# Attention scores as one plain float32 product each, with a second query group ahead of the probabilities' transposes

## The chip, the cores and the metric

One core of a Trainium2 chip runs the whole program. The metric is the device time of one execution in microseconds (us). PE is TensorE, DVE VectorE, ACT ScalarE, POOL GpSimd, SP the SyncE queue that starts most DMAs.

## What is computed

A transformer layer over x of 2 x 2048 tokens with 512 features: cross attention to 77 context tokens (16 heads of 32 features), then a feed forward layer with fake quantization. Cut to what matters:

```python
q = layernorm(x) @ Wq.T + bq ; k = ctx @ Wk.T + bk ; v = ctx @ Wv.T + bv      # 16 heads of 32
attn = softmax(q @ k.T * 32 ** -0.5)                                         # 77 keys
x = x + (attn @ v) @ Wo.T + bo
xn = layernorm(x)
sx = sigmoid(clip_x) * max(abs(xn)) / 127        # one scale over all tokens
h = silu(xq @ Wgate_q.T) * (xq @ Wup_q.T)        # xq: xn rounded to multiples of sx; weights per row
sh = sigmoid(clip_down) * max(abs(h)) / 127      # again one scale
x = x + hq @ Wdown_q.T
```

The two maxima over everything cut the kernel into three stages: attention, gate and up products, down product. Only the first is touched here.

## The kernel before, in words

The attention stage walks over 8 tiles of 512 tokens (TILES), each of 4 subtiles of 128 (SUBS, index k). Tiles 0 and 1 and the last two are written out, 2 to 5 are a hardware loop over pairs; `par` is t % 2. The text numbers a step as (k, hf), where half hf = 0, 1 has eight heads (an octet).

Large products use split operands: a number is kept as a "lead" in fp32r (ACT copies with rounding) and a "trail", the rest (DVE subtracts), and a product is lead x lead + trail x lead + lead x trail, three fp32r matmuls. q_proj (L1527), o_proj (L1626) and, before the change, scores (L1560) are made so.

For tile t the engines do:
- scores(t, k, hf), PE, L1560: for each of two feature groups g three products, each as two 64-row matmuls r of 154 columns (2 heads x 77 keys, placed block-diagonally in `kbd`), into two PSUM banks. The stationary operand is q's 128 tokens.
- neg_max (DVE, L1023) over each head's keys, exps (ACT, L714; eight instructions a half), inv_sum (DVE, L1029 and L1039), octet (POOL, L573 and L579: probabilities times 1/sum).
- p_T(t, n), PE, L1595, n = 0 to 9 ("T"): the probabilities' transposes, five to an octet, in banks 2 + n % 4. pT_copy0 (ACT, L725) or, for n in COPY1, pT_copy1 (DVE, L1048) empties them. attn ("A", L1612 and L1616) multiplies an octet by v, o_lead (ACT, L743) and o_trail (DVE, L1052) split its result, o_proj (L1626) multiplies by Wo and x1 (DVE, L1058) adds the residual, with its bias (res_bias, POOL, L585).
- For the next tile: x_T (PE, L1507), x_lead and x_trail (L696, L1007), q_proj ("Q", L1527) in banks g % 2, q_lead (ACT, L702) and q_trail (DVE, L1013). For the tile after it: ln1_stats, ln1_mean (DVE), ln1 and ln1_out (POOL, L545, L563).
- For the tile before: ln2_stats, ln2_mean, which gives neg_mean (DVE, L1072), abs_dev (ACT, L736) and ln2_max (DVE, L1084). abs_dev(k) writes one buffer, `dev`, that ln2_max(k - 1) must have read.
- Feed forward weights, one job of rows u = 0, 1 twice a tile: w_max and w_inv (DVE, L929 to L945), w_round (POOL, L537), w_whole (ACT, L670), then an SP transpose and the next load.

The order on each in-order engine is written out by hand. The first half of a tile runs over k: scores, o_proj(t - 1, k) and x_T(t + 1, k) on PE; x_lead and exps on ACT; neg_max, inv_sum, x_trail, x1, ln1_stats and w_max on DVE. The order on PE is scores(0, 0), x_T(0), scores(0, 1), o_proj(0), scores(1, 0), o_proj(1), x_T(1), scores(1, 1), scores(2, 0), o_proj(2), x_T(2), scores(2, 1), scores(3, 0), x_T(3), o_proj(3), scores(3, 1). x_T(3) waits for the exponentials (2, 0), whose bank it takes. The second half follows the list SECOND_HALF on PE, ACT and DVE alike, with other steps hung on its items (LN2_AT, w_whole, ln1_mean). "O" is the first half of o_proj(t, 0), for which all of the next tile's queries must have been copied. T0 waits for the probabilities of (3, 0), T9 for T5's copy, A1 for copies 5 to 9.

Ahead of tile 0 stand K's projection (k_proj, L1471, plain float32), V's (v_proj, L1482), the split of Wq and Wo and the placing of keys. Tile 0 has its halves in another order (octet by octet), and on POOL it does ln1(2), ln1_out(2), then w_round(0, 1), then res_bias. The last tile has an order of its own.

```python
SECOND_HALF = [("Q", 0), ("T", 0), ("T", 1), ("T", 2), ("T", 3), ("Q", 1), ("T", 4), ("Q", 2), ("A", 0),
               ("Q", 3), ("T", 5), ("T", 6), ("T", 7), ("T", 8), ("T", 9), ("O", 0), ("A", 1)]
COPY1 = (1, 3, 6)
LN2_AT = {("T", 3): "M", ("T", 4): "01", ("Q", 2): "23", ("A", 0): "R"}
```

Of the kernel before, what the change touches and what calls it, by code (L numbers as in the profile page):

```python
# [33 lines left out]
P = 128  # L34
B, N, C = 2, 2048, 512
# [3 lines left out]
TILE = 512  # L39
# [23 lines left out]
SECOND_HALF = [("Q", 0), ("T", 0), ("T", 1), ("T", 2), ("T", 3), ("Q", 1), ("T", 4), ("Q", 2), ("A", 0),  # L63
# [25 lines left out]
    xT=KT, x_lead=KT, x_trail=KT, q_proj=KT, q_lead=KT, q_trail=KT,  # L89
# [10 lines left out]
def build(nc, x, ctxT, WqT, WkT, WvT, WoT, bq, bk, bv, bo, clip_x, clip_down, w_gu, w_down, out):  # L100
# [8 lines left out]
    with top:  # L109
# [51 lines left out]
        qT = sb(s1, "qT", [P, 2, KT, TILE], F32R)  # L161
# [3 lines left out]
        kbd = sb(s1, "kbd", [P, B, 2, KT, HK], F32R)  # L165
# [5 lines left out]
        dev = sb(s1, "dev", [P, C], F32)  # L171
# [52 lines left out]
        def dev_of(t, k):  # L224


            if not isinstance(t, int) or t < TILES - 2:
                return dev[:, :]
            return dev_last[:, t % 2, k, :]
# [5 lines left out]
        def k_placed(g):  # L235
            return pr[:, 2 + g // 2, g % 2 * B * HK:(g % 2 + 1) * B * HK].rearrange("p (b n) -> p b n", b=B)
# [277 lines left out]
        def _(pool):  # L514
# [147 lines left out]
        def _(act):  # L662
# [82 lines left out]
            def tile(t, par, first):  # L745
# [11 lines left out]
                for s in SECOND_HALF:  # L757
                    if s[0] == "Q":
                        q_lead(t + 1, s[1])
# [39 lines left out]
            for g in range(KT):  # L799
                k_lead(g)  # L800
            q_lead(0, 0)
            q_lead(0, 1)
            wo_lead()
            q_lead(0, 2)
            exps(0, 0, 0)
            exps(0, 1, 0)
            q_lead(0, 3)
# [92 lines left out]
        def _(dve):  # L900
# [55 lines left out]
            def k_place(g):  # L956
# [6 lines left out]
                for b in range(B):  # L963
                    ins = dve.scalar_tensor_tensor(
                        k_placed(g)[:, b, :].rearrange("p (e n) -> p e n", e=2),
# [3 lines left out]

            def k_trail(g):  # L970

                dve.wait_ge(sem("k_lead"), g + 1)
                dve.tensor_tensor(kbd[:, :, 1, g, :], k_placed(g), kbd[:, :, 0, g, :].bitcast(F32), ALU.subtract)\
                   .then_inc(sem("k_trail"), 1)

# [33 lines left out]

            def q_trail(t, g):  # L1010
                after(dve, "q_lead", t, g)
                q = q_of(t)
                done(dve.scalar_tensor_tensor(q[:, 1, g, :], ps[:, g % 2, :], bqk[:, 0, g:g + 1],  # L1013
                                              q[:, 0, g, :].bitcast(F32), ALU.add, ALU.subtract), "q_trail")
# [104 lines left out]
            def tile(t, par, nth2, first):  # L1119
                if begins(t):  # L1120
                    first_half()
                for k in range(0 if begins(t) else SUBS):
# [6 lines left out]
                    if k >= 2:  # L1129
                        w_max(t, 0, [k - 2])  # L1130
# [3 lines left out]
                    if nth2 is not None:  # L1134
                        ln1_stats(t + 2, par, nth2, k)
                    inv_sum(t, k, 0)
                if not begins(t):
                    w_max(t, 1, [0, 1])
                    inv_sum(t, SUBS - 1, 1)
                    w_inv(t, 0)  # L1140
                    w_inv(t, 1)
                for s in SECOND_HALF:
                    if s[0] == "Q":
                        q_trail(t + 1, s[1])
# [9 lines left out]
                    if s == ("Q", 1) and begins(t):  # L1154
                        wo_trail()
                        w_max(t, 1, [0, 1])
                        w_inv(t, 1)
# [88 lines left out]
            for g in range(KT):  # L1246
                k_trail(g)
            for k in range(SUBS):
                ln1_stats(1, 1, 1, k)
            q_trail(0, 0)  # L1250
            ln1_mean(1)
            q_trail(0, 1)
# [3 lines left out]
            q_trail(0, 2)  # L1256
# [3 lines left out]
            q_trail(0, 3)  # L1260
# [201 lines left out]
        def _(pe):  # L1462
# [33 lines left out]
            def x_T(t, par, k):  # L1496
# [7 lines left out]
                else:  # L1504
                    after(pe, "q_trail", t - 1, 3 if isinstance(t, int) and t == 1 else 2)
# [4 lines left out]
            def q_proj(t, g):  # L1510
# [6 lines left out]
                else:  # L1517
                    after(pe, "q_trail", t, g - 2)
# [12 lines left out]
            def scores(t, par, k, hf):  # L1531
                if begins(t):
                    pe.wait_ge(sem("k_trail"), KT)
                    after(pe, "q_trail", t, KT - 1 if hf else 1)
                    if nth_half(t, k, hf) >= len(FIRST_PAIRS):
                        after(pe, "exps", t, nth_half(t, k, hf) - len(FIRST_PAIRS))
                elif ends(t):
                    n = nth_half(t, k, hf)
                    if n == 0:
                        after(pe, "q_trail", t)  # L1540
# [12 lines left out]
                else:  # L1553
                    after(pe, "q_trail", t)
# [346 lines left out]
```

## Time and profile before

| | us |
|---|---|
| median of 3 runs (lowest to highest) | 630.26 (629.58 to 633.8) |
| the profiled execution, its own time | 626.86 |
| its span | 625.1 |
| attention stage in it | 0 to about 376 |
| gate and up products | about 380 to 536 |
| down product and output | about 539 to 625 |

The profile is of one execution. Busy time is the time in which an engine had an instruction of its own under way; an idle time in brackets stands before the instruction, with what ended it. Matmuls are pipelined: the last record of a group ends after the next group has started, so the step from start to start says what a group cost. A row of the timeline merges neighbouring instructions of a line. A plain float32 matmul leaves two records, an fp32r one leaves one (its type is shown as f32 too). PEclk is the granted share of TensorE's full 2.4 GHz.

### The profile page before, as it was taken

The numbers are of one execution on the slowest core, as the hardware profiler recorded it, in microseconds if no ns is written. First come the engines' busy times: TensorE is split into PE (matmuls) and PEld (weight loads), VectorE is DVE, ScalarE is ACT, GpSimd is POOL, SyncE is SP. The second block draws the span as 40 slices with busy tenths as digits, with TensorE's granted clock in tenths as the row PEclk, the third lists the DMA queues.
The fourth block names the chain that finished last, engine by engine and source line by source line (L and its number), as shares of the span: only waits on it lengthen the run. The fifth ranks groups of instructions, "written<-read, shape, count | busy, mean of one in ns | idle before, by whom it ended". The sixth has DMA issues, their size and how long they took to land. (4 is left out here: it accounts for less than half of the span.)

```text
span 625.1 us, 11177 instructions
## 1 busy us (share of the span) xinstructions
PE 588.0 (94%) x3568; PEld 362.9 (58%) x3568; DVE 505.5 (81%) x1042; ACT 392.0 (63%) x1095; POOL 249.1 (40%) x296
## 2 busy tenths in 40 slices
PE   7999799989989999999998998999999999998996
PEld 4757476677776766767766655444444444443442
DVE  6989298698695895986965896999999988886986
ACT  2584495786777867967868746455554453699600
POOL 4247958659578587586635740000000000000110
PEclk9999899999999999999999999999999999999999
DMA  8804303522533335117137215331223144289757
GB/s 297 322 2 139 101 2 136 149 95 107 124 135 87 85 134 135 49 52 195 68 118 202 90 24 175 101 97 38 86 84 101 34 138 189 78 327 245 128 93 183
DMA packets 50800, 77.27 MB, mean 124 GB/s; under 512 B 35251, under 2 KB 36275, under 8 KB 45504
## 3 DMA queue, kind: packets, MB, share of 16 engines
q1 hardware_dynamic: 49536, 69.09, 34.1%
q0 software_dynamic: 1216, 7.61, 6.5%
q8 instruction: 22, 0.36, 0.2%
q14 instruction: 26, 0.21, 0.1%
HBM read 45.83 MB, written 22.55 MB: 109 GB/s over the span
## 5 line engine op out<-in xcount | busy, mean ns | idle before, releaser
L1823 PE MATMUL ps<-xqT,wguT 128*128 128x512 bf16 x680 | 148.1, 379 | 0.8 <-DVE x1in L1373 0.6
L714 ACT ACTIVATE pr<-ps,nmx 128x77 f32<-128x77 f32 x512 | 135.7, 378 | 14.4 <-DVE nmx L1023 13.8
L1823 PEld LDWEIGHTS ps<-xqT,wguT 128*128 128x128 bf16 x680 | 65.6, 98 | 82.9 <-DVE hs L1373 4.5
L871 ACT ACTIVATE sg<-ps,sgu_x 128x512 f32<-128x512 f32 x88 | 60.3, 687 | 75.6 <-PE ps L1823 71.7
L1626 PE MATMUL ps<-wo,oT 128*128 128x512 f32 x384 | 98.9, 403 | 2.3 <-DVE oT L1052 1.2
L655 POOL DMA_DIRECT2D out<-x1in x7 | 6.5, 923 | 229.5 <-DVE x1in L1437 229.5
L1527 PE MATMUL ps<-xT,wq 128*128 128x512 f32 x384 | 96.0, 399 | 1.4 <-DVE oT L1013 1.1
L1527 PEld LDWEIGHTS ps<-xT,wq 128*128 128x128 f32 x384 | 69.7, 188 | 22.2 <-issue 5.9
L1626 PEld LDWEIGHTS ps<-wo,oT 128*128 128x128 f32 x384 | 69.0, 188 | 20.2 <-issue 3.2
L579 POOL TENSOR_TENSOR pr<-pr,inv 128x512 f32<-128x512 f32 x64 | 67.4, 1053 | 5.0
L1861 PE MATMUL ps<-wdT,wguT 128*128 128x512 bf16 x308 | 67.2, 379 | 1.8 <-DVE wguT L1426 1.7
L573 POOL TENSOR_TENSOR tails<-pr,inv 128x52 f32<-128x52 f32 x128 | 33.0, 279 | 78.1 <-DVE inv L1039 78.1
L1373 DVE SCALAR_TENSOR_TENSOR hs<-ps,sgu_x,sg 128x512 f32 (+1 forms) x66 | 49.3, 747 | 10.2 <-ACT sg L871 8.5
L714 ACT ACTIVATION_READ_ACCUMULATOR pr<-ps,nmx 128x1 f32 x224 | 52.9, 241 | 0.0
L1861 PEld LDWEIGHTS ps<-wdT,wguT 128*128 128x128 bf16 x308 | 29.8, 98 | 39.2 <-DVE wguT L1426 3.2
L1023 DVE TENSOR_REDUCE nmx<-ps 128x8 f32<-128x616 f32 x64 | 49.6, 780 | 3.5 <-PE ps L1560 2.8
L563 POOL TENSOR_SCALAR xin<-xin,mv,rstd 128x512 f32<-128x512 f32 x24 | 51.2, 2139 | 0.7
L1560 PEld LDWEIGHTS ps<-kbd,qT 64*128 64x128 f32 x672 | 40.9, 188 | 17.0 <-issue 14.4
L890 ACT ACTIVATE hs<-hs,cst (+3 forms) x39 | 48.1, 1325 | 4.0 <-DVE cst L1402 4.0
L1052 DVE TENSOR_TENSOR oT<-ps,oT 128x512 fp32r<-128x512 f32 x32 | 20.6, 684 | 36.5 <-ACT oT L743 36.5
L1560 PE MATMUL ps<-kbd,qT 64*128 64x154 f32 x672 | 47.5, 281 | 1.4 <-ACT pr L714 1.4
L585 POOL TENSOR_TENSOR res<-res,wdT 128x2048 f32<-128x2048 f32 x8 | 36.5, 4566 | 23.3 <-DMA res<-x 23.3
(142 smaller groups left out, 895.7 us busy)
## 6 DMA issues: line engine op xcount, KB each, us to landing
res<-x SPq DMA_DIRECT2D x8, 1024.0 KB, 5.4
out<-res SPq DMA_DIRECT2D x8, 1024.0 KB, 4.4
x1in<-out SPq DMA_DIRECT2D x8, 1024.0 KB, 5.1
xin<-x SPq DMA_DIRECT2D x7, 1024.0 KB, 6.5
out<-x1in POOLq DMA_DIRECT2D x7, 1024.0 KB, 8.0
stage<-w_gu SPq DMA_DIRECT2D x11, 512.0 KB, 3.5
h_dram<-x1in SPq DMA_DIRECT2D x22, 256.0 KB, 2.0
hs<-h_dram SPq DMA_DIRECT2D x2, 2816.0 KB, 11.5
```

The lines of the kernel that those rows point to most:

```text
L563: done(pool.tensor_scalar(row, row, mv1[:, k, 0:1], rstd1[:, k:k + 1], ALU.subtract, ALU.mult), "ln1_out")
L579: done(pool.tensor_tensor(rows, raw[:, :, 0:SPLIT], heads.unsqueeze(2).to_broadcast([P, 2 * GH, SPLIT]), ALU.mult), "probs")
L714: m = act.activation(pr[:, k, h * KEYS:(h + 1) * KEYS], src, ACT.Exp, bias=nmx[:, k, at:at + 1], scale=-1.0, **sums)
L871: done(act.activation(sg[:, n % 2, :], ps[:, 2 * GU_BANK[n], :], ACT.Silu, scale=sgu_x[:, it:it + 1]), "silu")
L890: ins = act.activation(blk, blk, ACT.Identity, bias=col(MAGIC), scale=col(INVH))
L1023: done(dve.tensor_reduce(nmx[:, k, heads], src, AX.X, ALU.min), "neg_max")
L1373: done(dve.scalar_tensor_tensor(dst, ps[:, 2 * GU_BANK[n] + 1, :], sgu_x[:, IT + it:IT + it + 1], sg[:, n % 2, :], ALU.mult, ALU.mult), "h")
L1527: m = pe.matmul(ps[:, g % 2, :], wq[:, a, k, g * P:(g + 1) * P], xT[:, b, k, :], start=(n == 0), stop=(n == len(steps) - 1))
L1560: m = pe.matmul(ps[:, s_bank(t, k, hf) + r, g % 2 * HK:(g % 2 + 1) * HK], q_of(t)[rows, a, g, k * P:(k + 1) * P], kbd[rows, par, b, g, :], ...
L1626: m = pe.matmul(o_bank(t, k), oT[:, a, g, k * P:(k + 1) * P], wo[:, b, g, :], start=(g == 0 and s == 0), stop=(g == KT - 1 and s == 2))
L1823: m = pe.matmul(ps[:, 2 * GU_BANK[n] + part, :], wguT[:, k, part * I + it * P:part * I + (it + 1) * P], xqT[:, par, k, :], start=(k == 0), ...
L1861: mm = pe.matmul(ps[:, 4 * par + k, :], hq[:, par, j, k * P:(k + 1) * P], wdT[:, j, :], start=(j == 0), stop=(j == IT - 1))
```

## The change

Scores take queries and keys as plain float32: one product instead of three. So k_lead, k_trail and q_trail are gone, q_lead becomes q_out, writes unsplit queries, and has two buffers (one a tile parity), so that it waits for the scores of two tiles ago. `kbd` holds unsplit keys and k_place writes it directly. The space is used for two `dev` buffers: abs_dev(k) waits for ln2_max(k - 2). In SECOND_HALF, Q1 stands before T0. w_whole(t, 0) is hung on Q2 instead of Q1, w_whole(t, 1) on O0 instead of T8. On DVE w_max(t, 0) leaves the first half's k = 2, 3 and stands behind it, and at k = 3 ln1_stats moves behind inv_sum(3, 0). In tile 0 w_max and w_inv stand ahead of the second half, and POOL rounds the weights before ln1(2).

```diff
-SECOND_HALF = [("Q", 0), ("T", 0), ("T", 1), ("T", 2), ("T", 3), ("Q", 1), ("T", 4), ("Q", 2), ("A", 0),
+SECOND_HALF = [("Q", 0), ("Q", 1), ("T", 0), ("T", 1), ("T", 2), ("T", 3), ("T", 4), ("Q", 2), ("A", 0),
                ("Q", 3), ("T", 5), ("T", 6), ("T", 7), ("T", 8), ("T", 9), ("O", 0), ("A", 1)]
...
-        qT = sb(s1, "qT", [P, 2, KT, TILE], F32R)
+        qT = sb(s1, "qT", [P, 2, KT, TILE], F32)
...
-        kbd = sb(s1, "kbd", [P, B, 2, KT, HK], F32R)
+        kbd = sb(s1, "kbd", [P, B, KT, HK], F32)
+        dev = sb(s1, "dev", [P, 2, C], F32)
...
@@ POOL, tile 0
                 if begins(t):
+                    w_round(t, 1)
                     ln1(t + 2)
                     ln1_out(t + 2, par)
-                    w_round(t, 1)
                     res_bias(par, nth)
@@ ACT
-            def k_lead(g):
-                act.wait_ge(sem("k_placed"), g + 1)
-                act.activation(kbd[:, :, 0, g, :], k_placed(g), ACT.Copy).then_inc(sem("k_lead"), 1)
-            def q_lead(t, g):
+            def q_out(t, par, g):
                 after(act, "q_proj", t, g)
-                if not (isinstance(t, int) and t == 1):
-                    after(act, "scores", t - 1)
-                done(act.activation(q_of(t)[:, 0, g, :], ps[:, g % 2, :], ACT.Identity, bias=bqk[:, 0, g:g + 1]), "q_lead")
+                after(act, "scores", t - 2)
+                done(act.activation(qT[:, par, g, :], ps[:, g % 2, :], ACT.Identity, bias=bqk[:, 0, g:g + 1]), "q_out")
...
-                elif k:
-                    after(act, "ln2_max", t, k - 1)
+                elif k >= 2:
+                    after(act, "ln2_max", t, k - 2)
                 else:
-                    after(act, "ln2_max", t - 1)
+                    after(act, "ln2_max", t - 1, k + 2)
...
-                    if s == ("Q", 1) and not first:
+                    if s == ("Q", 2) and not first:
                         w_whole(t, 0)
-                    if s == ("T", 8):
+                    if s == ("O", 0):
                         w_whole(t, 1)
@@ DVE
-            def k_trail(g):
-            def q_trail(t, g):
...
                 if begins(t):
                     first_half()
+                    w_max(t, 1, [0, 1])
+                    w_inv(t, 1)
                 for k in range(0 if begins(t) else SUBS):
...
                     x1(t - 1, 1 - par, k)
-                    if k >= 2:
-                        w_max(t, 0, [k - 2])
                     neg_max(t, k, 1)
                     if k < SUBS - 1:
                         x_trail(t + 1, k)
-                    if nth2 is not None:
-                        ln1_stats(t + 2, par, nth2, k)
+                        if nth2 is not None:
+                            ln1_stats(t + 2, par, nth2, k)
                     inv_sum(t, k, 0)
                 if not begins(t):
+                    if nth2 is not None:
+                        ln1_stats(t + 2, par, nth2, SUBS - 1)
+                    w_max(t, 0, [0, 1])
                     w_max(t, 1, [0, 1])
                     inv_sum(t, SUBS - 1, 1)
                     w_inv(t, 0)
                     w_inv(t, 1)
                 for s in SECOND_HALF:
-                    if s[0] == "Q":
-                        q_trail(t + 1, s[1])
@@ PE, scores
                 for g in (2 * hf, 2 * hf + 1):
-                    for s, (a, b) in enumerate(((0, 0), (1, 0), (0, 1))):
-                        for r in range(2):
-                            rows = slice(P // 2 * r, P // 2 * (r + 1))
-                            m = pe.matmul(ps[:, s_bank(t, k, hf) + r, g % 2 * HK:(g % 2 + 1) * HK],
-                                          q_of(t)[rows, a, g, k * P:(k + 1) * P], kbd[rows, par, b, g, :],
-                                          start=(s == 0), stop=(s == 2))
+                    for r in range(2):
+                        rows = slice(P // 2 * r, P // 2 * (r + 1))
+                        m = pe.matmul(ps[:, s_bank(t, k, hf) + r, g % 2 * HK:(g % 2 + 1) * HK],
+                                      qT[rows, par, g, k * P:(k + 1) * P], kbd[rows, par, g, :],
+                                      start=True, stop=True)
```

Elsewhere waits for "q_trail" become waits for "q_out", and those for "k_trail" waits for "k_placed". In tile 0 wo_trail on DVE moves from Q1 to T4.

## Rows read from the trace of the kernel before

**Rows 1.** The page's first part: busy us, share of the span, instructions, by engine
```profile
PE 588.0 (94%) x3568; PEld 362.9 (58%) x3568; DVE 505.5 (81%) x1042; ACT 392.0 (63%) x1095; POOL 249.1 (40%) x296
```

**Rows 2.** Busy time by stretch (PE, PEld, DVE, ACT, POOL, PEclk, DMA share, GB/s)
```profile
64.00:73.70 9.70, 5.96 (x39) 2.48 (x36) 1.02 (x2) 2.85 (x5) 9.70 (x6) 0.85 0.20 52
...
244.61:287.17 42.56, 40.63 (x297) 30.32 (x289) 33.76 (x78) 32.44 (x121) 30.04 (x36) 1.00 0.31 87
```

**Rows 3.** List of waits, 0 to 376 us: us in total, times, longest
```profile
PE ps L1595 <- POOL pr L579: 6.9, 6, 1.2
```

**Rows 4.** Groups of PE's weight loads: busy us, mean ns, then idle before
```profile
L1560 PEld LDWEIGHTS ps<-kbd,qT 64*128 64x128 f32 x672 | 40.9, 188 | 17.0 <-issue 14.4 <-ACT pr L714 2.7
```

**Rows 5.** Timeline of PE, the tile from 244.61 to 287.17 (start, us, line)
```profile
244.61 0.90 PE L1560 MATMUL ps<-kbd,qT 64*128 64x154 f32 x12
245.44 0.66 PE L1507 MATMUL ps<-ident,xin 128*128 128x128 f32 x4
...
252.73 1.57 PE L1560 MATMUL ps<-kbd,qT 64*128 64x154 f32 x24
...
259.75 0.66 PE L1507 MATMUL ps<-ident,xin 128*128 128x128 f32 x4 [0.54 <-ACT pr L714]
...
263.94 3.02 PE L1527 MATMUL ps<-xT,wq 128*128 128x512 f32 x12
268.15 1.97 PE L1595 MATMUL ps<-ident,pr 128*128 128x128 f32 x16 [1.20 <-POOL pr L579]
269.87 2.99 PE L1527 MATMUL ps<-xT,wq 128*128 128x512 f32 x12
272.70 0.60 PE L1595 MATMUL ps<-ident,tails 128*128 128x128 f32 x4
...
283.40 1.63 PE L1626 MATMUL ps<-wo,oT 128*128 128x512 f32 x6
...
287.17 0.90 PE L1560 MATMUL ps<-kbd,qT 64*128 64x154 f32 x12
```

**Rows 6.** Timeline of PE: K's projection, and attention's first octet in tile 3
```profile
13.41 4.37 PE L1471 MATMUL ps<-pr,kv_raw 128*128 128x154 f32 x32
...
190.64 1.13 PE L1612 MATMUL ps<-pT,v_sb 64*128 64x512 f32 x4
191.70 1.09 PE L1616 MATMUL ps<-pT,v_sb 64*32 64x512 f32 x16
```

**Rows 7.** Timelines of PE, ACT and POOL before and in tile 0
```profile
24.63 3.01 PE L1527 MATMUL ps<-xT,wq 128*128 128x512 f32 x12 [1.06 <-DVE oT L1013]
...
70.24 1.59 PE L1612 MATMUL ps<-pT,v_sb 64*128 64x512 f32 x4 [3.75 <-ACT pT L725]
71.76 1.96 PE L1616 MATMUL ps<-pT,v_sb 64*32 64x512 f32 x16
73.65 1.14 PE L1560 MATMUL ps<-kbd,qT 64*128 64x154 f32 x12
...
68.36 1.15 ACT L670 ACTIVATE stage<-stage,cst 128x1024 bf16<-128x1024 f32 x1 [3.01 <-POOL stage L537]
...
57.20 9.79 POOL L563 TENSOR_SCALAR xin<-xin,mv,rstd 128x512 f32<-128x512 f32 x4
...
68.30 9.02 POOL L585 TENSOR_TENSOR res<-res,wdT 128x2048 f32<-128x2048 f32 x2
```

**Rows 8.** Timelines of ACT and DVE in tiles 4 and 5
```profile
204.72 0.60 ACT L696 ACTIVATE xT<-ps 128x512 fp32r<-128x512 f32 x1 [1.65 <-issue]
...
257.13 0.33 ACT L714 ACTIVATE pr<-ps,nmx 128x77 f32<-128x77 f32 x1 [0.40 <-DVE nmx L1023]
...
265.70 1.84 ACT L714 ACTIVATE pr<-ps,nmx 128x77 f32<-128x77 f32 x8 [0.83 <-DVE nmx L1023]
...
274.70 0.21 DVE L1072 TENSOR_SCALAR neg_mean<-mvt 128x4 f32<-128x4 f32 x1
...
276.54 0.72 ACT L736 ACTIVATE dev<-res,neg_mean 128x512 f32<-128x512 f32 x1 [0.81 <-DVE amax L1084]
```

More of the change, by code:

```diff
@@ L88 @@
     ln1_stats=SUBS, ln1_mean=SUBS, ln1_var=1, ln1_rstd=1, ln1_out=SUBS,
-    xT=KT, x_lead=KT, x_trail=KT, q_proj=KT, q_lead=KT, q_trail=KT,
+    xT=KT, x_lead=KT, x_trail=KT, q_proj=KT, q_out=KT,
     scores=2 * SUBS, neg_max=2 * SUBS, exps=2 * SUBS, row_sum=SUBS, inv_sum=2 * SUBS, tails=2 * SUBS, probs=2 * SUBS,
@@ L164, in build @@
         wo = sb(s1, "wo", [P, 2, KT, C], F32R)
-        kbd = sb(s1, "kbd", [P, B, 2, KT, HK], F32R)
+        kbd = sb(s1, "kbd", [P, B, KT, HK], F32)
+        dev = sb(s1, "dev", [P, 2, C], F32)
+        sb(s1, "free_by_kbd", [P, B * KT * HK - 2 * C], F32)
         v_sb = sb(s1, "v_sb", [P, B, C], F32)
@@ L170, in build @@
         pT = sb(s1, "pT", [P, CHUNKS, TILE], F32)
-        dev = sb(s1, "dev", [P, C], F32)
+        sb(s1, "free_by_dev", [P, C], F32)
         neg_mean = sb(s1, "neg_mean", [P, SUBS], F32)
@@ L227, in dev_of @@
             if not isinstance(t, int) or t < TILES - 2:
-                return dev[:, :]
+                return dev[:, k % 2, :]
             return dev_last[:, t % 2, k, :]
@@ L758, in tile @@
                     if s[0] == "Q":
-                        q_lead(t + 1, s[1])
+                        q_out(t + 1, 1 - par, s[1])
                     if s[0] == "T" and s[1] not in COPY1:
                         pT_copy0(t, s[1])
-                    if s == ("Q", 1) and not first:
+                    if s == ("Q", 2) and not first:
                         w_whole(t, 0)
-                    if s == ("T", 8):
+                    if s == ("O", 0):
                         w_whole(t, 1)
@@ L798, in _ @@
             wq_lead(1)
[L799 to L802, printed above, removed]
+            q_out(0, 0, 0)
+            q_out(0, 0, 1)
             wo_lead()
-            q_lead(0, 2)
+            q_out(0, 0, 2)
             exps(0, 0, 0)
             exps(0, 1, 0)
-            q_lead(0, 3)
+            q_out(0, 0, 3)
             exps(0, 2, 0)
@@ L964, in k_place @@
                     ins = dve.scalar_tensor_tensor(
[L965 removed]
+                        kbd[:, b, g, :].rearrange("p (e n) -> p e n", e=2),
                         ps[:, 4 + g, b * KEYS:(b + 1) * KEYS].unsqueeze(1).to_broadcast([P, 2, KEYS]),
@@ L968, in k_place @@
                 ins.then_inc(sem("k_placed"), 1)
-            def k_trail(g):
-                dve.wait_ge(sem("k_lead"), g + 1)
-                dve.tensor_tensor(kbd[:, :, 1, g, :], k_placed(g), kbd[:, :, 0, g, :].bitcast(F32), ALU.subtract)\
-                   .then_inc(sem("k_trail"), 1)
             def ln1_stats(t, par, nth, k):
@@ L1008, in x_trail @@
                      "x_trail")
-            def q_trail(t, g):
[L1011 to L1014, printed above, removed]
             def neg_max(t, k, hf):
@@ L1153, in tile @@
                         ln1_mean(t + 2)
-                    if s == ("Q", 1) and begins(t):
+                    if s == ("T", 4) and begins(t):
                         wo_trail()
-                        w_max(t, 1, [0, 1])
-                        w_inv(t, 1)
                     ln2_step = LN2_AT.get(s, "") if not (first and par == 0) else ""
@@ L1245, in _ @@
             k_place(3)
-            for g in range(KT):
-                k_trail(g)
             for k in range(SUBS):
                 ln1_stats(1, 1, 1, k)
-            q_trail(0, 0)
             ln1_mean(1)
-            q_trail(0, 1)
             ln1_out(1, 1)
@@ L1255, in _ @@
             neg_max(0, 1, 0)
-            q_trail(0, 2)
             inv_sum(0, 0, 0)
@@ L1259, in _ @@
             neg_max(0, 3, 0)
-            q_trail(0, 3)
             inv_sum(0, 1, 0)
@@ L1479, in v_proj @@
                     pe.wait_ge(sem("ld_wv"), 16)
-                    after(pe, "q_trail", 0, 2)
+                    after(pe, "q_out", 0, 2)
                 for k in range(KT):
@@ L1504, in x_T @@
                 else:
-                    after(pe, "q_trail", t - 1, 3 if isinstance(t, int) and t == 1 else 2)
+                    after(pe, "q_out", t - 1, 3 if isinstance(t, int) and t == 1 else 2)
                 for s in range(SUBS):
@@ L1517, in q_proj @@
                 else:
-                    after(pe, "q_trail", t, g - 2)
+                    after(pe, "q_out", t, g - 2)
                 if begins(t) and g % 2 == 0:
@@ L1532, in scores @@
                 if begins(t):
-                    pe.wait_ge(sem("k_trail"), KT)
-                    after(pe, "q_trail", t, KT - 1 if hf else 1)
+                    pe.wait_ge(sem("k_placed"), KT)
+                    after(pe, "q_out", t, KT - 1 if hf else 1)
                     if nth_half(t, k, hf) >= len(FIRST_PAIRS):
@@ L1539, in scores @@
                     if n == 0:
-                        after(pe, "q_trail", t)
+                        after(pe, "q_out", t)
                         after(pe, "pT_copy0", t - 1)
@@ L1553, in scores @@
                 else:
-                    after(pe, "q_trail", t)
+                    after(pe, "q_out", t)
                     after(pe, f"pT_copy{hf}", t - 1)
                 for g in (2 * hf, 2 * hf + 1):
-                    for s, (a, b) in enumerate(((0, 0), (1, 0), (0, 1))):
-                        for r in range(2):
-                            rows = slice(P // 2 * r, P // 2 * (r + 1))
-                            m = pe.matmul(ps[:, s_bank(t, k, hf) + r, g % 2 * HK:(g % 2 + 1) * HK],
-                                          q_of(t)[rows, a, g, k * P:(k + 1) * P], kbd[rows, par, b, g, :],
-                                          start=(s == 0), stop=(s == 2))
+                    for r in range(2):
[3 more added lines that the diff above has]
+                                      start=True, stop=True)
                 done(m, "scores")
@@ L1633, in o_begin @@
                 after(pe, "o_trail", t, BEGUN - 1)
-                after(pe, "q_trail", t + 1)
+                after(pe, "q_out", t + 1)
                 if isinstance(t, int) and t == 0:
```

4 lines of the change are left out of this document (removed).

## The prediction

> **What bounds the kernel now.** Read the page first. PE is busy 588 of 625 us, DVE 505, ACT 392 [rows 1]. The change touches only the attention stage, so I cut that stage at the first score product of each tile. A steady tile takes 42.56 us with 40.63 us of it PE [rows 2]; the reader is to see that ACT and DVE have gaps of ten and nine us, and PE only two. The list of waits says where PE's own idle time lies: 6.9 us before the probabilities' transposes (L1595, six times, at most 1.2) [rows 3] and, in tile 0, 3.75 us at once before L1612 [rows 7]; in the tile itself another place shows, 0.54 before x's last transposes (259.75) [rows 5]. So PE bounds the tile, held up in every tile at two places, x's last transposes and the probabilities', by the chain score, maximum (DVE), exponential (ACT), sum (DVE), probabilities (POOL). A shorter PE stream alone would be given back at those two places, so each tile has to be followed step by step.
>
> **The price of a score call.** A call of scores() is six pairs of matmuls now (two g, three products, two row halves). One call takes 0.83 us until the next work starts (244.61 to 245.44); to the end of their last record 12 matmuls last 0.90 and 24 last 1.57 [rows 5]. So six more pairs cost 0.67 us, 0.112 a pair, and 0.16 of the 0.83 is fixed. 154 columns at the full clock of 2.4 GHz stream in 64 ns, so a pair is not bound by its columns; it waits for its weights (a load lasts 188 ns, two overlapping [rows 4]).
>
> After the change a call has two pairs of plain float32 products. The trace has such products elsewhere. K's projection, 154 columns too, shows two records a matmul: 16 matmuls, 32 records in 4.37 us, the last 0.29 long, so (4.37 - 0.29)/31 = 0.132 us a record [rows 6]. Do the two row halves overlap? L1612 is two 64-row matmuls of 512 columns into two banks: its four records take 1.06 us until L1616 starts. Four records one after the other, at 2 x 512 columns each, would be 4 x 0.427 = 1.7 us, two overlapping pairs 0.85 and a fixed part [rows 6]. They overlap. So a call becomes 4 x 0.132 + 0.16 = 0.69 us: 0.14 less, and 64 calls save 9.0 us of PE. Bounds: below, four loads at 0.112, 0.61 a call (0.22 less); above, no overlap, 8 x 0.132 + 0.16 = 1.22 (0.39 more). I take 0.69, since both of its rows are of this kind of product.
>
> The Trainium skill (FP8 and Floating Point Precision) counts four passes through the array for true float32. The trace agrees: 0.264 us for 154 columns is 4.1 times 64 ns. Counted by passes alone the change would go from three to four, 0.13 us more a call and some 8 us more in all; the row of 0.112 us a pair, where 64 would do, is why I don't follow it.
>
> **Start and tile 0.** The third query group waits 1.06 us for the first q_trail (24.63, behind four k_trail and four statistics on DVE) [rows 7]; it now waits for ACT's copy alone, done before PE gets there: -1.06. The first four calls come in twos: 2 x 0.28 = -0.55. Of the next four, between which PE waits for exps anyway, I count -0.3. Then the large wait: attention's second octet stands idle 3.75 us until 70.24 [rows 7]. ACT's last copy is queued behind w_whole(0, 1), which waited 3.0 us for the rounding on POOL, and that behind 9.8 us of ln1_out, from 57.20 to 67.0. The change puts the rounding first and w_whole after that copy: both causes go, -3.75. PE then also ran slowly: granted clock 0.85 in 64.0 to 73.7 [rows 2]; L1612, L1616 and the next score call lasted 1.59, 1.96 and 1.14 us (from 70.24) against 1.13, 1.09 and 0.90 elsewhere [rows 5 to 7]: -1.6. That makes -5.3 (the wait and this). What is late next: POOL. The residual's bias for tiles 0 and 1 ends after ln1_out, as before, at 68.30 + 4.5 = 72.8, and comes at most 1.5 us earlier, while tile 1 starts near 66.4 and x1(0, 0) wants the bias near 70.4: DVE waits some 0.9 us: +0.9.
>
> **A steady tile (244.61 to 287.17), times from its start.** PE reaches x_T(3) at 14.60 and waits 0.54 for the exponentials (2, 0), done at 15.1 [rows 5]. With seven cheaper calls it gets there at 13.6. ACT is full in this stretch but for 0.40 us before these very exponentials, waiting for their maximum [rows 8]; w_max leaves DVE here and that wait shrinks, so 14.6. PE gains 0.5 there and 0.14 in the last call: Q0 starts at 18.65 instead of 19.33 (263.94). Q1 (2.83 us) now follows, so T0 would start at 24.3. Before it started at 23.54 after 1.20 us of waiting for POOL; its probabilities come earlier, if anything (w_max and ln1_stats leave the space before inv_sum(3, 0), and ACT's 0.83 us for the maximum behind w_max goes [rows 8]). No wait remains. From T0 to the end it was 19.02 us; less Q1's 2.83 (269.87 to 272.70) and 0.35 of waiting for the last q_trail ahead of O0 (283.40), 15.84 [rows 5].
>
> The four q_trail (0.66 us each) come off DVE, but it was not the bound in the second half. What is late there is ACT. From T3's end to neg_mean were 5.0 us (269.87 to 274.91) [rows 5, 8], now 4.4, since one copy is done earlier. Behind it ACT has, in order, two abs_dev, q_out, w_whole(t, 0), two abs_dev, two o_lead, q_out and pT copy 5. Queued without a gap each steps 0.1 less than it lasts: four abs_dev 2.48 (0.72 each; the 0.81 idle between them goes, dev being double), w_whole 1.05 (1.15), and five copies of 512 columns of 0.55 to 0.6, 2.8 [rows 7, 8]: 6.35, with the 4.4 together 10.75 us. PE in that time does T4, Q2, A0, Q3 and T5 to T8: from 269.87 to O0 at 283.40 are 13.53 us, less Q1, the 0.35 and T9's own 0.39, so 9.96 [rows 5]. And T9 wants the bank that copy 5 empties. So a new wait of 0.8 to 0.9 (I take 0.9), and O0 and A1 are queued behind it. Its bounds are 0, and 2.5 if the maxima now placed before inv_sum(3, 1) push DVE's copies back. The later w_whole(t, 1) costs nothing: copy 9 ends 1.0 us earlier for it, and its turn and load have until the next tile's w_max.
>
> Period: 24.3 + 15.84 + 0.9 = 41.1, or -1.45. In tiles 2 and 4 ACT first stands 1.65 us at the loop's turn (204.72) [rows 8], by which its exponentials begin some 0.6 us late; with that -1.4 on average, six tiles -8.4. Last tile: eight calls of 0.14 at most, -1.1, at least 0; its first scores wait for exponentials as the first half here does, so -0.3, an estimate. Wq, feed forward and output stages: nothing moved, 0.
>
> Sum: -1.06 - 0.55 - 0.3 - 5.3 + 0.9 - 8.4 - 0.3 = -15.0. From the profiled execution's 626.86 us (span 625.1, 1.8 around it) that is 611.9. The median of the runs is 630.26, 3.4 above that execution, and I subtract from it: 615.3.
>
> **Rivals.**
> A, the waits take it all: x_T(3) stays at 15.1, T9 waits 2.0 to 2.5, and a steady tile stays near 42.6. For: ACT is full in the first half. Against: three visible causes leave (w_max, single dev, the T0 wait). -6.6 in all, 623.7. Chance 0.13.
> B, none of the waits: a tile is then PE's own 42.56 less 2.1 idle, less 1.1, so 39.4, and the sum -25.7: 604.6. For: ACT's sum in a tile is only 32.4 us. Against: its order. 0.12.
> C, the row halves don't overlap in these short products: 1.22 us a call. PE is the bound again: 39.4 + 8 x 0.53 = 43.6 a tile, +1.0 six times, start and tile 0 +3.0 - 1.06 - 5.3 + 0.9, last tile +0.8: +4.3, slower, 634.6. It turns to a loss from about 1.15 us a call. Against it L1612 alone. 0.05.
> D, weights don't load while the same rows stream. A pair of records is then 0.112 + 0.132 = 0.24, a call 1.13, a tile 42.9, all in all -1.5: 628.8. Against: the pairs of 0.112 now are shorter than a load and 64 ns in a row. 0.05. The Trainium skill (TensorE: Matmul & The Clock Gate, Part 3) states as observed that a load overlaps a running matmul only in another row group; K's projection, 0.132 us a record on all rows with loads of 190 ns, disagrees.
>
> **How the numbers follow.** Forecast 0.65, with its own range 611 to 620 from T9's bounds and the call's lower end. The range reaches into B and to A: 607 to 623. About 1% (6 us) is what a measurement of this kernel tells from no change. Faster by more: forecast, B and two thirds of A, 0.86. Within: the rest of A, D and some of C, 0.11. Slower 0.03.
>
> **What would show it.** A score call of 0.69 us alone and 1.22 for two; right if L1560 has 512 records starting in pairs. No 3.75 us wait before L1612 and a clock near 1.00 there. T0 follows Q1 without a gap; x_T(3) waits about 1 us for exponentials; T9 waits for ACT's copy 5; period 41 us. DVE x1 in tile 1 waits for POOL L585. Wrong would be a call over 0.83 us, a period over 42, or a new wait elsewhere in the tile.

## The result, and the profile after

| | before | after |
|---|---|---|
| median of 4 runs, us | 629.92 | 613.54 |
| lowest to highest | 627.84 to 633.8 | 613.41 to 613.72 |
| span of the profiled execution | 625.1 | 611.9 |

The ratio is 0.973, with a 95% interval of 0.969 to 0.978: 16.4 us by medians, 13.2 us by the two profiled executions. The kernel before varies from run to run by 6 us, the changed one by 0.3, and the profiled execution of the kernel before (626.86 us) was quicker than its four timed runs. The traces below account for 13.2 us.

The first part of the changed kernel's page, which answers to [rows 1]:

```profile
PE 577.8 (94%) x3291; PEld 352.8 (58%) x3312; DVE 486.5 (80%) x1006; ACT 388.2 (63%) x1091; POOL 248.4 (41%) x296
```

PE lost 10 us of busy time. Its busy time by stretch, tile 5 and then the last tile, with columns as in [rows 2]:

```profile
234.57:276.17 41.60, 39.49 (x264) 29.01 (x256) 31.83 (x74) 32.04 (x121) 29.85 (x36) 1.00 0.29 89
316.68:358.17 41.49, 37.09 (x243) 26.03 (x235) 33.36 (x72) 29.21 (x116) 27.89 (x32) 1.00 0.38 118
```

The tile shrank by 0.96 us, and PE's work in it by 1.14. Cut at the same places, the two spans compare so:

| | before | after | gain | forecast |
|---|---|---|---|---|
| start and tile 0, to the first score of tile 1 | 73.65 | 66.53 | 7.1 | 7.2 |
| tiles 1 to 6 | 255.8 | 250.2 | 5.6 | 7.5 |
| last tile | 41.6 | 41.5 | 0.1 | 0.3 |
| after attention | 254.0 | 253.7 | 0.3 | 0 |

PE's timeline after, at the end of tile 0 and in tile 1. It answers to [rows 7]: the 3.75 us wait ahead of attention's second octet is gone, its two rows (64.45 and 65.51) take their usual time, and the new wait for the residual's bias stands at 72.30.

```profile
64.45 1.13 PE L1579 MATMUL ps<-pT,v_sb 64*128 64x512 f32 x4
65.51 1.09 PE L1583 MATMUL ps<-pT,v_sb 64*32 64x512 f32 x16
66.53 0.80 PE L1527 MATMUL ps<-kbd,qT 64*128 64x154 f32 x8
...
72.30 3.00 PE L1593 MATMUL ps<-wo,oT 128*128 128x512 f32 x12 [1.25 <-DVE res L1033]
```

Who makes it wait, from DVE's timeline of the same kernel:

```profile
71.56 0.69 DVE L1033 TENSOR_TENSOR res<-ps,res 128x512 f32<-128x512 f32 x1 [2.24 <-POOL res L580]
```

DVE stands idle 2.24 us until POOL is done. Without this wait x1 would still have had to wait for PE's product (in the run with the rows on DVE, below, it starts 1.1 us earlier). POOL's timeline has both biases in one row, the first of them done near 71.5:

```profile
66.91 9.09 POOL L580 TENSOR_TENSOR res<-res,wdT 128x2048 f32<-128x2048 f32 x2
```

PE's timeline of tile 5, which answers to [rows 5]:

```profile
234.57 0.80 PE L1527 MATMUL ps<-kbd,qT 64*128 64x154 f32 x8
235.30 0.66 PE L1475 MATMUL ps<-ident,xin 128*128 128x128 f32 x4
...
242.57 1.32 PE L1527 MATMUL ps<-kbd,qT 64*128 64x154 f32 x16
243.82 3.04 PE L1593 MATMUL ps<-wo,oT 128*128 128x512 f32 x12
...
249.59 0.66 PE L1475 MATMUL ps<-ident,xin 128*128 128x128 f32 x4 [1.04 <-ACT pr L704]
...
253.63 5.75 PE L1495 MATMUL ps<-xT,wq 128*128 128x512 f32 x24
259.23 1.91 PE L1562 MATMUL ps<-ident,pr 128*128 128x128 f32 x16
...
269.21 1.91 PE L1562 MATMUL ps<-ident,pr 128*128 128x128 f32 x16
272.11 0.66 PE L1562 MATMUL ps<-ident,tails 128*128 128x128 f32 x4 [0.99 <-ACT pT L715]
```

A score call takes 0.73 us (234.57 to 235.30) and two take 1.25 (242.57 to 243.82): 0.13 a record pair and 0.21 fixed. x_T(3) waits 1.04 us, T0 follows Q1 at once, T9 waits 0.99 for copy 5. ACT's timeline shows what is behind the first and the last of these:

```profile
246.97 0.33 ACT L704 ACTIVATE pr<-ps,nmx 128x77 f32<-128x77 f32 x1 [0.39 <-DVE nmx L998]
...
265.85 1.34 ACT L726 ACTIVATE dev<-res,neg_mean 128x512 f32<-128x512 f32 x2 [3.64 <-DVE neg_mean L1047]
```

The first row is the same 0.4 us as in [rows 8]. The second is the head of the late chain: ACT stands 3.6 us for neg_mean and then works without a gap down to copy 5. The maximum that the first row waits for stands behind x_trail(1) in DVE's timeline:

```profile
244.88 0.69 DVE L988 TENSOR_TENSOR xT<-ps,xT 128x512 fp32r<-128x512 f32 x1 [0.66 <-ACT xT L687]
```

The 0.66 us in that row are a wait for ACT's own x_lead(1). The line L1527 has 512 records in the whole trace, eight to a call, as the prediction asked.

### The profile page after: what moved, and what is told of

It is laid out like the page before. It is cut to its first block and busy times, and to the rows that moved or that the text cites. A ratio compares the mean times of both kernels' runs of the same rounds, so it can differ in the third digit from the quotient of the medians.

```text
span 611.9 us, 10603 instructions
## 1 busy us (share of the span) xinstructions
PE 577.8 (94%) x3291; PEld 352.8 (58%) x3312; DVE 486.5 (80%) x1006; ACT 388.2 (63%) x1091; POOL 248.4 (41%) x296
## 5 line engine op out<-in xcount | busy, mean ns | idle before, releaser
L859 ACT ACTIVATE sg<-ps,sgu_x 128x512 f32<-128x512 f32 x88 | 60.3, 687 | 75.4 <-PE ps L1790 71.5
L1495 PE MATMUL ps<-xT,wq 128*128 128x512 f32 x384 | 94.0, 397 | 0.4 <-DVE wdT L942 0.3
L558 POOL TENSOR_SCALAR xin<-xin,mv,rstd 128x512 f32<-128x512 f32 x24 | 49.7, 2080 | 0.7
L1527 PE MATMUL ps<-kbd,qT 64*128 64x154 f32 x512 | 46.6, 310 | 2.3 <-ACT pr L704 2.3
L1527 PEld LDWEIGHTS ps<-kbd,qT 64*128 64x128 f32 x512 | 35.5, 186 | 19.1 <-issue 16.1
```

The lines of the kernel that those rows point to most:

```text
L558: done(pool.tensor_scalar(row, row, mv1[:, k, 0:1], rstd1[:, k:k + 1], ALU.subtract, ALU.mult), "ln1_out")
L859: done(act.activation(sg[:, n % 2, :], ps[:, 2 * GU_BANK[n], :], ACT.Silu, scale=sgu_x[:, it:it + 1]), "silu")
L1495: m = pe.matmul(ps[:, g % 2, :], wq[:, a, k, g * P:(g + 1) * P], xT[:, b, k, :], start=(n == 0), stop=(n == len(steps) - 1))
```

## The experiments

Two theories went in. W: in a tile the order of ACT and DVE sets two places, x_T(3) and T9 (before the change T0), and PE's savings ahead of these are given back. S: PE's sum sets the tile, so what counts is how many microseconds of matmuls go. The kernel before was timed again with each of the three groups of runs, at 629.3, 628.6 and 631.1 us. I compare medians of the kernels themselves, with ratios where a sign hangs on them. A "steady tile" is tile 5.

**The products alone.** From the changed kernel all orders, tile 0 and the single dev are put back:

```diff
-SECOND_HALF = [("Q", 0), ("Q", 1), ("T", 0), ...
+SECOND_HALF = [("Q", 0), ("T", 0), ("T", 1), ("T", 2), ("T", 3), ("Q", 1), ...
...
                     x1(t - 1, 1 - par, k)
+                    if k >= 2:
+                        w_max(t, 0, [k - 2])
                     neg_max(t, k, 1)
```

> The kernel before with the plain float32 products alone (no query and key splits, one dev buffer, every order as before). Theory W, the waits set the tile: x_T(3) and T0 stand where the exponentials and probabilities put them, so a steady tile gains only the 0.35 us before O0, 6 x -0.35; the start gains 2; tile 0's 3.75 us wait stays. About -4 us, ratio near 0.994. Theory S, PE's sum sets the tile: 64 calls of 0.10 us less and no q_trail, -9 or more, ratio 0.985 or below.

622.7 us, ratio 0.986 (0.978 to 0.994). The ratio doesn't decide: it lies next to the 0.985 of S, and the interval reaches the 0.994 of W. The trace does. The span is 620.9, 4.2 below that of before, and a steady tile takes 42.42 instead of 42.56. 48 score calls in tiles 1 to 6 are cheaper by 0.10 us each, 4.8 us in all; five of the six tiles gain 0.07 to 0.34, tile 4 loses 0.46, and together they gain 0.4. In tile 3 PE saves 0.7 us ahead of x_T(3), and the wait there grows from 0.56 to 1.10; T0 waits as before (PE's timeline):

```profile
169.85 0.66 PE L1474 MATMUL ps<-ident,xin 128*128 128x128 f32 x4 [1.10 <-ACT pr L704]
...
178.24 1.97 PE L1561 MATMUL ps<-ident,pr 128*128 128x128 f32 x16 [1.27 <-POOL pr L574]
```

So of the 13.2 us the cheaper products bring only 4.2, and 3.9 of these lie ahead of tile 1: the removed wait of 1.06 for the first q_trail, cheaper calls, and a wait before the second octet that is 2.93 instead of 3.75 us. Behind this shorter wait the clock held, which is worth 1.3 us by the start-to-start times (2.08 instead of 3.41). Busy time by stretch over the octet in this kernel:

```profile
67.68:69.76 2.08, 2.08 (x21) 0.48 (x21) 0.00 (x0) 0.00 (x0) 2.08 (x1) 1.00 0.40 80
```

**Tile 0's weight job alone,** on the kernel before:

```diff
                 if begins(t):
+                    w_round(t, 1)
                     ln1(t + 2)
                     ln1_out(t + 2, par)
-                    w_round(t, 1)
...
-                    if s == ("T", 8):
+                    if s == (("O", 0) if first else ("T", 8)):
                         w_whole(t, 1)
...
@@ DVE
                 if begins(t):
                     first_half()
+                    w_max(t, 1, [0, 1])
+                    w_inv(t, 1)
...
                     if s == ("Q", 1) and begins(t):
                         wo_trail()
-                        w_max(t, 1, [0, 1])
-                        w_inv(t, 1)
```

> The kernel before with only tile 0's weight job moved (w_max, w_inv and w_round earlier, w_whole(0, 1) behind copy 9). Theory W: the wait of 3.75 us and the slow clock behind it go, -5.3, the bias wait comes, +1: -4 to -5 us, ratio 0.993, no granted clock under 0.95 in tile 0. Rival: the wait is only passed on to the bias or to another engine in tile 1: under 1 us gained, ratio 0.999. If the spread of the kernel before (627.8 to 633.8) comes from that stall, this kernel's runs lie within 0.5 us.

623.3 us (622.6 to 623.6), ratio 0.987 (0.979 to 0.994). Tile 1 starts at 68.48 instead of 73.65, 5.2 us earlier for a forecast of 5.3, and the bias wait appears, 0.64 us here. The span fell by 3.3 us only: tile 1, with the bias wait, took 0.4 us longer, and tile 4 took 44.18 instead of 42.78. Its T9 waits 0.86 us there, which it doesn't do in the kernel before; why is not traced. In its trace the octet runs at full clock (busy time by stretch of this kernel, around the octet):

```profile
60.00:76.00 16.00, 15.36 (x113) 11.28 (x114) 8.49 (x15) 10.58 (x34) 16.00 (x6) 1.00 0.48 150
```

The same view of the kernel before, over the octet that follows the 3.75 us wait:

```profile
70.24:73.70 3.46, 3.46 (x22) 0.57 (x22) 0.00 (x0) 0.00 (x0) 3.46 (x2) 0.58 0.38 76
```

A mean granted clock of 0.58 is mostly the lower of the two levels, 1.2 GHz. The runs of this kernel lie within 1.0 us, where 0.5 was forecast; those of before in the same group lie 8.2 us apart (625.8 to 634.0). Each run has its mean granted clock on record, and this settles part of it: over 26 executions of the kernel before in the three groups the span rises, with few exceptions, as the clock falls, from 624.0 us at 0.998 to 632.2 at 0.981. The four runs with tile 0's job moved have 0.996 to 0.999, so the low clocks went with the stall. Two things stay open. By an estimate from these figures, a mean of 0.981 over 632 us is some 24 us at the lower level, while the traced execution (mean 0.996) has it for only about 3 us at the octet; where the slower executions have the rest, no trace shows. And the kernel with the products alone still has a wait of 2.93 us there, and its clocks are 0.994 to 1.000.

**One dev buffer,** on the changed kernel:

```diff
-                return dev[:, k % 2, :]
+                return dev[:, 0, :]
...
-                elif k >= 2:
-                    after(act, "ln2_max", t, k - 2)
+                elif k:
+                    after(act, "ln2_max", t, k - 1)
                 else:
-                    after(act, "ln2_max", t - 1, k + 2)
+                    after(act, "ln2_max", t - 1)
```

> The changed kernel with one dev buffer again. Theory W: ACT's late second half sets T9, so two gaps of 0.75 us come back ahead of copy 5, T9 waits 2.5 us instead of 1.0, six tiles +1.5: +9 us, near 622, ratio 0.988. Rival: the buffer is hidden behind PE work: within 1 us of 613.5, ratio 0.974.

634.5 us (629.6 to 637.3), 21 us more than with two, and 0.7% more than the kernel before (ratio 1.007, 1.003 to 1.011). The traced execution is the quickest, 629.6, so its trace accounts for 16.0 of the 21 us. T9 waits 2.3 to 2.9 us, 1.7 to 1.9 more in each of six tiles, as W has it; that makes 10.7 us. The other 5.4 us that the six tiles lose are the clock. PE's timeline in tile 2:

```profile
150.34 1.12 PE L1562 MATMUL ps<-ident,tails 128*128 128x128 f32 x4 [2.85 <-ACT pT L715]
151.11 2.59 PE L1593 MATMUL ps<-wo,oT 128*128 128x512 f32 x6
```

Busy time over the stretch behind that wait:

```profile
150.40:158.00 7.60, 7.58 (x51) 4.67 (x52) 2.30 (x5) 4.18 (x7) 3.79 (x1) 0.82 0.80 219
```

T9 and O0 last 1.12 and 2.59 us instead of 0.66 and 1.64. The clock fell so in tiles 2, 4, 5 and 6 (43.9 to 45.2 us a tile), behind waits of 2.85, 2.81, 2.75 and 2.30. It held at 1.00 in tiles 1 and 3, behind 2.58 and 2.76. So the length of the wait alone doesn't decide.

**Q1 back behind T3,** all else as changed:

```diff
-SECOND_HALF = [("Q", 0), ("Q", 1), ("T", 0), ("T", 1), ("T", 2), ("T", 3), ("T", 4), ("Q", 2), ("A", 0),
+SECOND_HALF = [("Q", 0), ("T", 0), ("T", 1), ("T", 2), ("T", 3), ("Q", 1), ("T", 4), ("Q", 2), ("A", 0),
```

> The changed kernel with Q1 back behind T3. Theory W: T0 then waits 0.3 us for the probabilities, but T3 and with it DVE's copies, neg_mean and ACT's chain come some 0.9 us earlier, so T9 waits hardly: a tile 0.5 to 0.7 us shorter, near 610, ratio 0.968. Rival, as the change is arranged: Q1 covers T0's wait, so without it 1.0 to 1.2 us a tile come back: near 620, ratio 0.985.

609.3 us, 4.2 less than the change. The second query group ahead of the transposes costs time. PE's timeline, tile 5: neither T0 (253.77) nor T9 (268.52) has a wait.

```profile
253.77 1.97 PE L1562 MATMUL ps<-ident,pr 128*128 128x128 f32 x16
255.49 2.99 PE L1495 MATMUL ps<-xT,wq 128*128 128x512 f32 x12
...
268.52 0.66 PE L1562 MATMUL ps<-ident,tails 128*128 128x128 f32 x4
```

(T9 still waits 0.74 us in tile 4.) So T0's old wait of 1.2 us goes without Q1. What removes it shows in DVE's timeline of the kernel with the products alone, where the old order stands, in tile 4:

```profile
217.32 0.68 DVE L917 TENSOR_REDUCE wmax<-stage 128x1 f32<-128x512 f32 x1
217.92 0.79 DVE L998 TENSOR_REDUCE nmx<-ps 128x8 f32<-128x616 f32 x1
218.62 0.69 DVE L962 BATCH_NORM_STATS2 stats<-xin 128x6 f32<-128x512 f32 x1
219.22 0.18 DVE L1014 RECIPROCAL inv<-sm 128x8 f32<-128x8 f32 x1
```

Ahead of inv_sum(3, 0) (219.22), for which the probabilities wait, stand w_max and ln1_stats, 0.6 us each. The change moves both; no run moves only one. Q1's new place delays T3 and neg_mean, which in tile 5 starts 31.0 us after the tile's start with Q1 first (265.57) and 30.3 with Q1 back (261.87), and with them copy 5.

**One fp32r product.** The types of qT and kbd become fp32r; the two products with the trails are left out.

```diff
-        qT = sb(s1, "qT", [P, 2, KT, TILE], F32)
+        qT = sb(s1, "qT", [P, 2, KT, TILE], F32R)
-        kbd = sb(s1, "kbd", [P, B, KT, HK], F32)
+        kbd = sb(s1, "kbd", [P, B, KT, HK], F32R)
```

> The changed kernel with the one score product in fp32r instead of plain float32; this leaves out the two products with the trails of query and key, so its scores have fp32r's precision. A score call drops from 0.73 us to 0.21 + 2 x 0.112 = 0.43. Theory W: in a steady tile PE only waits longer at x_T(3), 3 us instead of 1, and gains the 0.3 us of the last call; with the start -3 to -4, near 610, unless a wait of 3 us lets the clock fall. Theory S: 64 x 0.30 = -19, near 594.

615.4 us (614.8 to 617.0): with 64 calls of 0.38 us instead of 0.73 it is 1.9 us slower than the change. S is out. W's -3 to -4 wasn't reached either, as it had reserved for a falling clock. PE waits 2.23 us at x_T(3), the o_proj behind it takes 4.6 us instead of 3.0, as PE's timeline in tile 1 shows:

```profile
84.22 0.63 PE L1475 MATMUL ps<-ident,xin 128*128 128x128 f32 x4 [2.23 <-ACT pr L704]
84.60 4.60 PE L1593 MATMUL ps<-wo,oT 128*128 128x512 f32 x12
```

Busy time over the stretch around them has the granted clock at 0.83:

```profile
80.00:90.00 10.00, 7.78 (x39) 5.76 (x38) 7.94 (x17) 8.84 (x48) 6.77 (x13) 0.83 0.00 1
```

The same happens in tiles 2 and 3, behind 2.06 and 2.15 us, and these three tiles are 1.0 to 1.15 us longer than in the changed kernel. In tile 5 the wait is 2.15 us too, the clock holds, and the tile is 0.6 us shorter (tile 6: 0.4), which is W's size; S would give 2.4. Tile 4, at full clock as well, is 0.3 us longer. Tile 1 also starts 1.4 us later, because the clock falls in tile 0, between 37.5 and 38.0, where PE has just waited for 0.94 and 0.45 us. Behind that V's projection, 3.60 us in the changed kernel, lasts 5.89:

```profile
36.78 0.63 PE L1475 MATMUL ps<-ident,xin 128*128 128x128 f32 x4 [0.94 <-DVE xT L988]
37.86 0.71 PE L1527 MATMUL ps<-kbd,qT 64*128 64x154 f32 x4 [0.45 <-ACT pr L704]
...
39.95 5.89 PE L1450 MATMUL ps<-kv_raw,wdT 128*77 128x512 f32 x8
```

Busy time by stretch around it:

```profile
38.00:46.00 8.00, 7.50 (x19) 3.40 (x20) 4.01 (x9) 4.24 (x18) 3.12 (x6) 0.59 0.00 0
```

**w_whole(t, 0) behind copy 9:**

```diff
-                    if s == ("Q", 2) and not first:
-                        w_whole(t, 0)
                     if s == ("O", 0):
+                        if not first:
+                            w_whole(t, 0)
                         w_whole(t, 1)
```

> The changed kernel with w_whole(t, 0) moved from Q2 behind copy 9, next to w_whole(t, 1). Theory W: ACT's chain ahead of copy 5 is 1.05 us shorter, so T9's wait of 1.0 us goes in six tiles: -5 to -6, near 608. Rival: the two w_whole in a row delay o_lead(2) and o_lead(3) and with them the next tile's first maximum by up to 1 us: no gain, 613.

608.3 us, -5.3. The wait at T9 is gone in all six tiles, and a steady one takes 40.57. PE's timeline of tile 5, T9 and the next tile's start:

```profile
267.67 0.65 PE L1562 MATMUL ps<-ident,tails 128*128 128x128 f32 x4
268.08 1.64 PE L1593 MATMUL ps<-wo,oT 128*128 128x512 f32 x6
...
271.73 0.80 PE L1527 MATMUL ps<-kbd,qT 64*128 64x154 f32 x8
```

**Two rows of tile 2's normalisation on DVE in tile 0:**

```diff
@@ POOL, tile 0
-                    ln1_out(t + 2, par)
+                    ln1_out(t + 2, par, range(2))
                     res_bias(par, nth)
...
@@ DVE
+                    if s == ("A", 0) and begins(t):
+                        ln1_out(t + 2, par, range(2, SUBS))
```

> The changed kernel with two of the four rows of ln1_out(2) on DVE in tile 0, behind the o_trails, where DVE stands idle: the residual's bias ends 4 us earlier. If the bias is what tile 1 waits for, the 1.25 us wait of PE goes and the chain of exponentials starts on time: -1.0 to -1.3, near 612.4. If ACT sets that tile all the same, under 0.4.

612.4 us, -1.2. x1 no longer waits for POOL but for PE's product, and tile 1 takes 41.41 instead of 42.62.

**Q1 back, the rows, and the maxima early:**

```diff
-                    neg_max(t, k, 0)
+                    if k < 2:
+                        neg_max(t, k, 0)
...
                     neg_max(t, k, 1)
+                    if 0 < k < SUBS - 1:
+                        neg_max(t, k + 1, 0)
                     if k < SUBS - 1:
                         x_trail(t + 1, k)
```

> Q1 behind T3 as in e4_q1_back, the rows as in e7_rows_dve, and on DVE neg_max(2, 0) and neg_max(3, 0) right behind neg_max(1, 1) and neg_max(2, 1), ahead of x_trail. My mis-step was to put ACT's 0.40 us wait for neg_max(2, 0) on w_max; it is x_trail(1), which waits for ACT's x_lead(1), that stands before it. If so, the wait goes and x_T(3) starts 0.4 us earlier: 609.3 less 2.4, near 607. If not, 609.

606.4 us, 2.9 below Q1 back alone. x_T(3) waits 0.54 us instead of 1.05 and a steady tile takes 40.46 instead of 41.01, with w_max at the same place in both. That confirms x_trail(1) as what kept the maximum (PE's timeline, tile 5):

```profile
243.12 0.66 PE L1480 MATMUL ps<-ident,xin 128*128 128x128 f32 x4 [0.54 <-ACT pr L704]
```

**Four combinations.** All start from the changed kernel and have the rows, the early maxima and w_whole(t, 0) late. They differ in Q1's place and in this swap on PE:

```diff
-                    if k in (0, SUBS - 1):
+                    if k == 0:
                         x_T(t + 1, 1 - par, k)
                     if k == 0:
                         scores(t, par, k, 1)
                     o_proj(t - 1, k)
-                    if 0 < k < SUBS - 1:
+                    if 0 < k:
                         x_T(t + 1, 1 - par, k)
```

> The changed kernel with w_whole(t, 0) late (-5.3 measured), the two rows on DVE (-1.2) and neg_max(2, 0) and (3, 0) early. If the three act at different places they add: 613.5 - 5.3 - 1.2 - 2.4 = 604.6. If early maxima only bring the T9 wait forward, 607.

604.2 us (603.2 to 604.9), steady tile 39.98: the three do add.

> e8_all_q1_back (606.4) with w_whole(t, 0) late. Both remove the wait at T9, so together they gain nothing more: within 0.7 us of 606.4. If ACT's chain still costs something after Q1 has moved, 605 or less.

604.9 us, 1.6 below the 606.4 of the same kernel with w_whole(t, 0) early: a miss of the main forecast, and a hit of its rival, 605 or less. The steady tile went from 40.46 to 40.14. PE's timelines show where: from T5's start to O0's start it took 2.37 us (263.05 to 265.42) and now takes 2.10 (262.49 to 264.59). So a delay of 0.3 us was left at T9, too short for an idle time to be noted in the row. The six tiles give 1.0 us in this way. The rest lies behind tile 6, where the granted clock fell in the one trace (0.50 from 358 to 360) and not in the other; so a difference of under 1 us between two kernels proves little by itself.

> As e11_late_early, and on PE x_T(3) behind o_proj(t - 1, 3) instead of ahead of it. Theory W: o_proj(3) no longer stands behind the wait for exponentials (2, 0), 2.9 us of work cover it, and with w_whole(t, 0) late no chain of ACT takes its place: a tile near PE's own sum, 39.7, so 3 us less than e11_late_early, near 602. Rival: ACT's x_lead(3) and with it the exponentials (3, 0) come 0.5 us later and T0 waits for them: no gain.

604.1 us: a miss, no gain from the swap. The wait at x_T(3) is gone, but PE now reaches T9 earlier than copy 5, which was not the named rival (T0), and the steady tile is 40.22:

```profile
263.58 0.66 PE L1567 MATMUL ps<-ident,tails 128*128 128x128 f32 x4 [0.70 <-ACT pT L715]
```

> As e9_swap with Q1 behind T3. Here PE comes to T0 about 1 us before the probabilities, which Q1 would cover: this is where Q1 ahead of T0 should pay. Theory W: T0 waits about 1 us a tile, 3 to 6 us slower than e9_swap. Rival: no difference from e9_swap, the order of Q1 is of no use anywhere.

609.9 us, 5.8 above the swap with Q1 first. Each tile's T0 waits 1.39 us for POOL:

```profile
253.54 1.97 PE L1567 MATMUL ps<-ident,pr 128*128 128x128 f32 x16 [1.39 <-POOL pr L574]
```

So what Q1 ahead of T0 is worth depends on what else is late. With the swap it pays 5.8 us, since T0 would wait. Without the swap it costs 4.2 us while w_whole(t, 0) stands in ACT's chain ahead of copy 5 (613.5 against 609.3), and nothing once w_whole is late (604.2 against 604.9). The best two kernels, the swap with Q1 first and the same without the swap, take 604.1 and 604.2 us, ratio 0.957 (0.954 to 0.960), 9.4 us below the changed kernel.

## Why the prediction was right

The time of 615.3 us is 1.8 above the measured 613.5. It comes from two errors of opposite sign. By its own sum, -15.0 against the profiled 626.86, the change should have given 611.9 for that execution; the traced executions differ by 13.2, so the sum was 1.8 too generous. To this I added the 3.4 us by which the median of before lay above its profiled execution, as if they belonged to the changed kernel too. They don't: its four runs lie within 0.3 us. By the runs on record they go with the granted clock, which was 0.996 in the profiled execution and down to 0.981 in others. That what is left is only 1.8 is in part luck.

- The score call: 0.73 us, forecast 0.69. The record pair was right (0.130 for 0.132); the fixed part is 0.21, not 0.16. So the saving is 0.10 for a call alone (0.125 each for two in a row), not 0.14. Overlap of the row halves was right, and rivals C and D are out: 0.13 for a pair of records leaves no room for a load of 0.11 or for halves in a row.
- The start: the 1.06 us went (Q0 to Q2 run on from 17.84), and tile 1 starts at 66.53, forecast 66.4.
- The 3.75 us wait and the slow octet: went, 5.2 us by the run that moves this job alone, forecast 5.3. The clock over all of tile 0 was 1.00, as asked. The bias: POOL as named, PE's wait 1.25 us, forecast 0.9. With it gone 1.2 us come back.
- x_T(3): the failed step is "w_max leaves DVE here and that wait shrinks, so 14.6". It started at 15.02. w_max stood behind x1(2), after the maximum in question; what stands before the maximum is x_trail(1), as the early maxima showed.
- T0: "No wait remains" held, but I credited Q1 as well as the two steps that leave DVE ahead of inv_sum(3, 0). These two do it without Q1, and Q1 ahead of T0 costs 4.2 us here: that part of the change was a loss that the sum didn't have.
- T9: wait 0.99 to 1.12 in tiles 2 to 5, forecast 0.9, for the reason given. Two dev buffers, w_whole and Q1 all bear on it as the chain said: one buffer less adds 1.7 us or more to it, w_whole late removes it, and so does Q1 back in all tiles but tile 4.
- The period: 41.60, forecast 41.1; 0.4 of it lies at x_T(3) and 0.2 from T0 on. Tiles 1 to 6 gave 5.6 us, forecast 7.5.
- Rival A was right at x_T(3) (15.02 for its 15.1) and wrong at T9 (1.0 us for its 2.0 to 2.5): of the cheaper products in a steady tile nearly all is given back, but the change's other parts remove waits, so a tile gains 0.96 us and not nothing. Rival B's 39.4 is not reached by any version; the shortest steady tile is 39.98.

The places of the waits were right; the terms mis-sized are the call's fixed part, the 0.4 us at x_T(3), the 0.3 us more at the bias, and the 3.4 us that were carried over.

## What to carry to other kernels

Before pricing a cheaper instruction, find the instruction behind it that waits for another engine: what is saved ahead of it is given back there, and here 48 cheaper calls, 4.8 us of PE, shortened the six tiles by 0.4 us until the waits were moved. When filler work is put in front of a wait, see what is queued after the filler; where the wait has gone for another reason, as with Q1, the filler only delays a later chain. For a wait on an in-order engine, read the instruction just ahead of the late producer, not the one that the diff happens to move.

## What the runs showed that I had not expected

- The clock can make a wait cost more than itself. Behind waits of 3.75 us (before), 2.3 to 2.85 (one dev) and 2.06 to 2.23 (one fp32r product) there are stretches with a granted clock of 0.58, 0.82 and 0.83. In the one trace with one dev buffer the waits cost 10.7 us and the clock another 5.4.
- How long the wait was doesn't tell whether the clock falls. It held behind 2.93 us (products alone), 2.58 and 2.76 (one dev) and 2.15 (one fp32r product), and it fell in tile 0 of the kernel with one fp32r product behind two waits of under 1 us each. At the end of the attention stage the same wait of 2.02 us for DVE stands in the kernel before (376.29), where the clock held, and in the changed one (363.38), where it was 0.67 over the next 5 us. What decides it no run here shows.
- Hence a shorter matmul can lengthen the kernel: a call of 0.38 us in place of 0.73 gave 615.4 us against 613.5.
- The time of a kernel follows its mean granted clock from run to run. The kernel before has 624.0 to 632.2 us of span at 0.998 to 0.981, one dev buffer 627.9 to 635.5 at 0.989 to 0.974; the changed kernel has 0.996 to 0.999 and repeats within 0.3 us. That the low clocks of the kernel before start from tile 0's stall is likely, since moving its cause removed them, but its slower executions have no trace.
